# Attention: the first transposes of a step in front of the output products

**Trace summary.** One profiled execution on the slowest core, in us unless ns is written; L12 is line 12 of the kernel. 1 busy time (PEld: TensorE's weight loads), 2 busy tenths in 40 slices (PEclk: granted clock), 3 DMA queues, 4 the chain that ended last, 5 costly groups with the idle time before them and its releaser, 6 DMA issues.

```text
span 846.0 us, 26514 instructions
## 1 busy us (share of the span) xinstructions
PE 791.1 (94%) x9599; PEld 706.3 (83%) x9600; DVE 412.3 (49%) x1396; ACT 502.2 (59%) x1302; POOL 461.9 (55%) x567
## 2 busy tenths in 40 slices
PE   6999889888999999969899999999999999999994
PEld 5899767676777777848899999999999999999994
DVE  3565468878888883979422222222222222222221
ACT  2565359888998984745754455554455554555550
POOL 2333445555555662520366666666666666666653
PEclk9999999999999999989999999999999999999997
DMA  9440103221100000785123333233333233333332
GB/s 310 139 116 22 50 3 85 67 56 45 43 14 15 16 4 27 245 283 206 40 40 51 52 47 48 45 50 50 50 46 48 46 50 50 50 46 48 45 46 26
DMA packets 44088, 57.51 MB, mean 68 GB/s; under 512 B 7744, under 2 KB 37056, under 8 KB 44000
## 3 DMA queue, kind: packets, MB, share of 16 engines
q0 software_dynamic: 17024, 20.25, 16.0%
q1 hardware_dynamic: 24224, 33.70, 12.3%
q10 hardware_dynamic: 2752, 2.37, 0.9%
HBM read 34.60 MB, written 19.41 MB: 64 GB/s over the span
## 4 chain that ended last, share of the span: by engine, by line
PE 51%; DMA 2%; DVE 2%; issue 1%; POOL 0%; DVEq 0%; POOLq 0%
PE ps_h L1398 31%; PE ps_y L1407 15%; PE ps_xt_moe L1388 2%; PE ps_h L1372 1%; DMA out<-y_sb,dest 1%; PE ps_y L173 1%; DMA x_in<-normed_rows,source_i 0%; DVE at_row L1243 0%; POOL out L1158 0%; DVE running L1210 0%; POOL prob_in L1144 0%; DVE work L1224 0%; DVE slot_f L1225 0%; DVE dense L1251 0%; DVE in_tile L1240 0%
## 5 line engine op out<-in xcount | busy, mean ns | idle before, releaser
L1398 PE MATMUL ps_h<-x_t,w_tile 128*128 128x128 f32 x2432 | 284.0, 275 | 0.0
L1398 PEld LDWEIGHTS ps_h<-x_t,w_tile 128*128 128x128 f32 x2432 | 277.6, 192 | 0.1
L1290 DVE TENSOR_TENSOR hidden_t<-gated,ps_h 128x512 f32<-128x512 f32 x76 | 52.2, 687 | 247.1 <-PE ps_h L1398 247.1
L1334 ACT ACTIVATE w_tile<-W 128x1024 f32 x152 | 152.4, 1049 | 25.0 <-issue 25.0
L1407 PE MATMUL ps_y<-W,hidden_t 128*128 x608 | 143.7, 380 | 0.0
L1158 POOL DMA_INDIRECT out<-y_sb,dest x76 | 123.3, 1622 | 31.9 <-issue 25.1
L1328 ACT ACTIVATE x_t<-ps_xt_moe 128x256 f32<-128x256 f32 x76 | 29.1, 383 | 173.9 <-PE ps_xt_moe L1388 173.9
L1144 POOL DMA_INDIRECT prob_in<-prob_rows,prob_at x76 | 76.9, 1012 | 91.8 <-DVE weight L1299 77.1
L1407 PEld LDWEIGHTS ps_y<-W,hidden_t 128*128 128x128 f32 x608 | 109.8, 191 | 11.8
L668 ACT ACTIVATE W<-ring 69x384 f32<-69x384 f32 (+1 forms) x192 | 93.5, 487 | 4.8 <-PE ring L758 2.8
L1114 POOL DMA_INDIRECT x_in<-normed_rows,source x74 | 78.6, 1062 | 24.6 <-issue 22.1
(11 more groups left out here) (182 smaller groups left out, 1355.6 us busy)
## 6 DMA issues: line engine op xcount, KB each, us to landing
W<-w SPq DMA_DIRECT2D x24, 512.0 KB, 5.6
W<-patches SPq DMA_DIRECT2D x19, 384.0 KB, 6.0
out<-store SPq DMA_DIRECT2D x35, 128.0 KB, 1.8
normed_rows<-store SPq DMA_DIRECT2D x35, 128.0 KB, 1.9
c_swap<-c_t SPq DMA_DIRECT2D x32, 69.8 KB, 2.4
rows<-txt ACTq DMA_DIRECT2D x3, 512.0 KB, 19.3
prob_in<-prob_rows,prob_at POOLq DMA_INDIRECT x76, 2.4
out<-y_sb,dest POOLq DMA_INDIRECT x76, 3.9
```

The source lines that it names most:

```text
L1290: dve.tensor_tensor(hidden_t[1 - par][:, :, :].rearrange("p c t -> p (c t)"), gated[:, :], ps_h[1 - par][:, 1, :], ALU.mult).then_inc(hidd ...
L1334: last = act.activation(w_tile[par][:, k, :], W12[k][:, bass.ds(expert * (2 * HID), 2 * HID)], ACT.Copy)
L1398: mm = pe.matmul(ps_h[1 - par][:, half, c * P:(c + 1) * P], w_tile[1 - par][:, k, half * HID + c * P:half * HID + (c + 1) * P], x_t[1 - pa ...
```

**Starting point.**

| what | value |
|---|---|
| median of 3 runs | 845.57 us |
| the profiled execution's own time | 847.75 us |
| its span | 846.0 us |
| TensorE matmul (PE) busy | 791.1 us (94%) |
| ScalarE (ACT) busy | 502.2 us (59%) |
| GpSimd (POOL) busy | 461.9 us (55%) |
| VectorE (DVE) busy | 412.3 us (49%) |
| PE and ACT busy from 230 to 270 us | 36.44 and 36.53 us of 40.00 |
| granted clock from 230 to 270 us | 1.00 |

**Computes.**

```python
cq = _layernorm(x @ W_dq, q_ln_g, q_ln_b)
Q = cq @ W_uq
ckv = _layernorm(x @ W_dkv, kv_ln_g, kv_ln_b)
K, V = split(ckv @ W_ukv)
scores = einsum('bqhd,bkhd->bhqk', q, k) / math.sqrt(float(DH))
scores = scores * tril(ones((S, S)))
scores = where(scores == 0, -inf, scores)
attn = softmax(scores, axis=-1)
out = einsum('bhqk,bkhd->bqhd', attn, v).reshape(B, S, D)
return out @ W_o.T
```

**Change tried.**

`turn(0)` stands in front of `times_v()` in TensorE's order, and `copy_turned(0)` in front of the copy of the output products in ScalarE's. The banks are dealt out anew: the first two transposes go to `ring[0]`, the third to `ring[1]`, which also holds `sums`. The waits follow: `turn(0)` waits until the second copy of the step before is done, `turn(1)` for the first copy of its own step, `turn(2)` for the copy of the output products.

```diff
         def turned_bank(r):
 
-            return ring[(0, 1, 0)[r]]
+            return ring[(0, 0, 1)[r]]
...
                 if active(0):
                     copy_projected(0)
+                if active(3):
+                    copy_turned(0)
                 if active(4):
                     m = s - 4
                     act.wait_ge(o_done, m + 1)
...
                     last.then_inc(o_copied, 1)
-                if active(3):
-                    copy_turned(0)
                 if active(0):
                     copy_projected(1)
...
                     if r == 0:
                         pe.wait_ge(probs_ready, m + 1)
-                        pe.wait_ge(gaps_cleared, 6)
-                        after(pe, pt_copied, 3 * m)
+                        after(pe, pt_copied, 3 * m - 1)
+                        if m == 0:
+                            pe.wait_ge(gaps_cleared, 6)
                     elif r == 1:
+                        pe.wait_ge(pt_copied, 3 * m + 1)
+                    else:
                         after(pe, o_copied, m)
-                    else:
-                        pe.wait_ge(pt_copied, 3 * m + 1)
...
                 if active(0):
                     project(0)
+                if active(3):
+                    turn(0)
+                if s > NP:
+                    fill(pe, ps_s[0][:, 0, 0:D], ident[:, :], env["rows"][:, 0, 0:D], 3)
                 if active(4):
                     times_v()
-                if s > NP:
-                    fill(pe, ps_s[0][:, 0, 0:D], ident[:, :], env["rows"][:, 0, 0:D], 3)
-                if active(3):
-                    turn(0)
                 if active(0):
                     project(1)
```

**Predicted.** ScalarE and TensorE were taken to share the limit in the attention steps. Eleven steps gaining 0.3 us (3.3 us) against 17 losing 0.16 us (2.7 us) gave 0.6 us faster, 845.0 us, range 838.5 to 851.0.

**Effect.** New time over old: 0.9949, so faster.

| | before | after |
|---|---|---|
| median, 20 runs each, in turn on the same chips | 847.77 us | 844.00 us |
| ratio after / before | | 0.9949, 95% interval 0.9929 to 0.9969 |
| the profiled execution, its span | 847.75 us, 846.0 us | 844.88 us, 843.1 us |
| first to last unit's exponentials (31 steps) | 205.23 us | 201.38 us |
| mean of 21 steps | 6.60 us (171.22 to 309.83 us) | 6.33 us (172.63 to 305.63 us) |

The account below looks back on a forecast made before the run.

Parts of the forecast that it names:

- Where ScalarE's wait goes: ScalarE's wait for stalled output products: copying the first transposes covers 0.44 us of each, net 0.2 to 0.35 us per step.
- TensorE's new wait for GpSimd: Ahead of the moved first transposes: TensorE waits 0.6 us for GpSimd's probabilities, and the products behind come late.
- The short step: An attention step without a stall grows from 6.1 to about 6.3 us.
- The sum of the steps: Over about 28 steps: 11 gain 0.3 us (3.3 us), 17 lose 0.16 us (2.7 us), 0.6 us faster.
- this chance: In TensorE's output products: the wait for the probabilities could shorten the stalls behind it; no size derived, range widened downwards.
- no change that counts: Whole kernel: 0.6 us faster, 845.0 us; chances: within 0.3% 0.34, faster by over 0.3% 0.38, slower 0.28.

**Why the prediction was right, and where a term was off.**

**The main cause.** The kernel became 0.5% faster (844.00 against 847.77 us) because both engines changed their order together. TensorE's unexplained stalls are gone (6.1 us from 171 to 310 us before, none after), and the wait for GpSimd that stands in their place (10.2 us) falls where ScalarE has the projection and then the first transposes to copy. So ScalarE's own waits for TensorE, from 165 to 310 us, fell from 12.2 to 6.3 us, and the mean of 21 steps from 6.60 to 6.33 us. Each half alone loses: with TensorE's order and banks alone the kernel took 860.29 us (ratio 1.0164), though it had only 0.8 us of such stalls, and with ScalarE's order alone 863.25 us (1.0209).

**Where ScalarE's wait goes: right in direction, too large in size.** The prediction said that the copy of the transposes, 0.98 us, would cover the products, which end 0.54 us later than before, so that 0.44 us of each wait behind a stall would go, 0.2 to 0.35 us of the step in the net. In the trace after, ScalarE waits 0.23 us ahead of the transposes' copy and 0.18 us ahead of the products' copy in the long steps and nearly nothing in the short ones, where the step shown of before had 0.83 us. But that step of before held a stall of 0.45 us in the products and no step of after from 171 us on holds one, so the fall is for the most part a stall that didn't come, and no wait that was covered. Where the new orders did meet a stall, with GpSimd's multiplication cut short, one of 0.52 us made the step 0.6 to 0.7 us longer (6.56 against 5.83 to 5.96 us); before, one of 0.45 us cost 0.76 us (6.87 against 6.11 us). The cover took about 0.1 us off, on these two steps.

**TensorE's new wait for GpSimd: right.** Forecast were about 0.6 us where the steps are short. Measured were 0.82 us in every second step up to 235 us and then 0.76 and 0.15 us in turn, 10.2 us from 171 to 310 us. Its price was shown by cutting GpSimd's multiplication short, so that this wait nearly ended: 832.74 us, ratio 0.9845, some 9 us below after, while the same cut in the kernel before moved nothing (ratio 0.9992, 0.9962 to 1.0021).

**The short step: right in the mean, not in the form.** It was to grow from 6.1 to about 6.3 us. From 235 us on it came out as a pair of 6.61 and 6.02 us, 6.32 us in the mean: a long step leaves time for GpSimd, so the next one waits only 0.15 us, ends early and makes the one behind it wait 0.76 us.

**The sum of the steps: a term mis-sized.** The prediction set 11 steps that gain 0.3 us against 17 that lose 0.16 us, a net of 0.6 us. In the trace of before it is the other way round: of the 28 steps 17 are longer than 6.4 us and 11 shorter. Of the 21 measured steps of before, 13 were longer than 6.4 us (6.90 us in the mean) and 8 took 6.10 or 6.11 us. Against the mean of after, the 13 gained 0.57 us each (7.4 us), the 8 lost 0.22 us each (1.8 us), a net of 5.6 us. Two things were off: stalled steps were counted too few, and a stalled step was taken to keep its stall. It doesn't: of the 6.1 us of stalls before, 5.1 us stood inside the products, and all are gone after. The prediction named this chance, but only as something that widened its range. Of the 5.6 us, about 0.7 us come from a lower clock in one step of before: it took 8.17 us with a granted clock of 0.83 around it and a stall of 1.06 us, while the same step with the same stall took 7.47 us at 1.00 in the old order with GpSimd's multiplication cut short. About 1.9 us were given back in the steps ahead of these, where the clock of after was lower. So 844.00 us lies inside the range of 838.5 to 851.0 us, and what was called no change that counts was a gain of 0.5%. That it lies only 1.0 us from the 845.0 us forecast is in part luck: the forecast started from 845.57 us and took off 0.6 us, and measured side by side before took 847.77 us and the change took off 3.8 us.

**What removes the stalls.** They stand at crossings, the places where one block of 256 instructions of TensorE ends and the next begins. Between 130 and 325 us the traces of before, after and five variants hold 58 stalls of over 0.15 us in which TensorE waits for nothing shown, and all 58 end at the same place of a block, within 3 instructions; between two of them in before TensorE ran 3073 instructions, 12 x 256 and one more, while 12 loads of 16 KB of instructions began. The change did not move the crossings out of the products. It left them without a stall:

| kernel, from 171 to 310 us | crossings inside the products | with a stall of over 0.15 us |
|---|---|---|
| before | 10 | 9 |
| before, GpSimd's multiplication cut short | 10 | 9 |
| before, with TensorE's wait for the probabilities ahead of the products | 10 | 1 |
| ScalarE's new order alone | 10 | 6 |
| TensorE's new order and banks alone | 8 | 1 |
| both orders, GpSimd's multiplication cut short | 8 | 2 |
| after | 9 | 0 |

So a wait of TensorE ahead of the products removes them with no order changed (from 5.1 to 0.2 us), and the new order does a part without the wait (2.5 us of stalls left in all, not 6.1 us). The kernels with fewer stalls than before have the first transposes ahead of the products, or hold TensorE up for longer in all (before by 6.4 us, waiting for ScalarE; with the wait alone by 13.3 us; with ScalarE's order alone by 18.9 us), or both; which of these it takes is not shown. But that the stalls are gone is no gain by itself. The wait alone left the mean step at 6.585 us and the kernel at 853.61 us (ratio 1.0075), since ScalarE waited for the products as before. In the kernel after, the wait falls where ScalarE has the projection and then the transposes to copy, so less of it reaches ScalarE.

**Still open.** From 165 to 310 us the queue of instruction loads moved 30 packets in before:

```profile
q8 instruction: 30, 0.49, 1.5%
```

0.49 MB in 30 packets are 16 KB each, four of them to about three steps. The Trainium skill, "Runtime: NRT & Kernel Launch", section "Instruction fetch mechanics", says that instructions are refilled in blocks of 16 KiB and that the crossing of a block is mostly hidden. The trace agrees on the size. On the second point it agrees for 17 of the 28 crossings of before between 171 and 310 us, which show no such stall; inside the products 9 of 10 do. That the stalls stand at the crossings is shown; why a crossing costs time in the burst of 64 short products (128 instructions in 1.21 us) and mostly not elsewhere (2 of 18 in before), and how an earlier wait spares it, is not: no run here moves a block's boundary. Nor is it shown why the runs with the wait alone have the lower clock more often, which lifts their median 4.5 us above its profiled execution.

**What to carry to other kernels.**

When two engines hand work to each other in turns, move both orders or neither: what one half frees, the other must be there to use. Before an operation is moved ahead, look at when its own input is ready, here 7.4 us behind the scores that it comes from (259.60 to 267.00 us in the kernel before): the gap that other work filled becomes a wait, and here that wait is worth more (9 us) than the whole change brought (4 us). Count how often a wait occurs over all steps before you multiply; two steps of a timeline are not a sample. And before a fall in a wait is put down to a new cover, look whether what caused the wait is still there.

**What the runs showed of the hardware that was not expected.**

- Stalls of TensorE that the profile calls "issue" stood at one fixed place in every 256 of its instructions, in all seven traces (58 of 58 between 130 and 325 us), and ended 2.2 to 3.0 us after a 16 KB load of instructions began. Before the change most of their time lay inside the burst of 64 small products (5.1 us of 6.1 us, longest 1.1 us); 9 of 10 crossings there stalled. After it, with waits of 0.15 to 0.82 us ahead of most bursts and three transposes between, none of 9 did.
- An engine that waits for its partner can settle into an alternation: 6.61 and 6.02 us in turn from about 235 us to the end, each wait setting up the next one's absence.
- GpSimd doing 0.85 us less in each step (1.90 to 1.05 us) changed nothing in the old order (ratio 0.9992) and brought 1.0% in the new one.
